# A graph layer with seven-product block sums: packed weight loads, a later start of the sums, and a reordered last block

**Trace summary.** How to read it: one execution, slowest core, us unless ns; L and a number is a source line. 1 busy time by engine, 2 the same in 40 slices (tenths; PEclk the granted TensorE clock), 3 DMA queues, 4 the chain that set the end, 5 groups by cost and what they waited for, 6 DMA issues and landing times.

```text
span 296.3 us, 4017 instructions
## 1 busy us (share of the span) xinstructions
PE 272.2 (92%) x1498; PEld 164.5 (55%) x1498; DVE 229.1 (77%) x406; ACT 175.7 (59%) x144; POOL 63.4 (21%) x166
## 2 busy tenths in 40 slices
PE   6889899999997899999999999999999999999910
PEld 6776368668765584444444444444444444588900
DVE  3656786687384599699968999986999997699926
ACT  2347859667648785678668656776567655871000
POOL 2467576755200020000110000001000010101100
PEclk9999799999999999999999999999999999999985
DMA  7995330331330779999999999999999999961122
GB/s 229 414 418 218 142 142 13 132 142 18 126 142 2 283 254 375 356 424 421 420 424 405 418 421 410 394 382 401 370 426 407 409 398 396 399 239 69 39 73 71
DMA packets 15652, 83.13 MB, mean 281 GB/s; under 512 B 2384, under 2 KB 3920, under 8 KB 7440
## 3 DMA queue, kind: packets, MB, share of 16 engines
q1 hardware_dynamic: 12736, 73.15, 63.0%
q0 software_dynamic: 2896, 9.72, 8.6%
HBM read 78.65 MB, written 4.21 MB: 280 GB/s over the span
## 4 chain that ended last, share of the span: by engine, by line
PE 53%; DVE 19%; ACT 11%; POOL 6%; DMA 5%; issue 4%; SPq 1%; DVEq 0%; ACTq 0%
PE bank L701 48%; ACT mask L390 4%; ACT xs L358 3%; DMA mask<-w_comb 2%; ACT ops L374 2%; PE bank L680 2%; PE bank L665 2%; DVE h_t L464 2%; ACT xs L379 2%; DMA rd_dram<-rdeg 2%; DVE mask L486 2%; DVE mask L489 1%; DVE mask L491 1%; DVE mask L487 1%; DVE moments L431 1%
## 5 line engine op out<-in xcount | busy, mean ns | idle before, releaser
L701 PE MATMUL bank<-mask,ops 128*128 128x512 f16 (+1 forms) x896 | 170.3, 352 | 0.0
L390 ACT ACTIVATE mask<-raw,steep_bias 128x2048 f16<-128x2048 int32 x64 | 125.5, 1997 | 45.1 <-PE bank L701 34.4
L701 PEld LDWEIGHTS bank<-mask,ops 128*128 128x128 f16 x896 | 87.4, 98 | 81.1
L665 PE MATMUL bank<-h_t,w_all 128*128 128x512 f32 x64 | 30.9, 628 | 4.9 <-ACT parts L368 4.9
L656 PE MATMUL bank<-w_all,h_t 128*128 128x256 f32 x128 | 29.0, 380 | 0.9 <-DVE h_t L464 0.9
L348 POOL DMA_DIRECT2D out<-parts x16 | 8.7, 545 | 98.2 <-DVE parts L566 98.2
L486 DVE TENSOR_TENSOR mask<-mask 128x1024 f16<-128x1024 f16 x32 | 21.9, 685 | 10.0 <-ACT mask L390 10.0
L480 DVE TENSOR_TENSOR ops<-parts,ops 128x1792 f16<-128x1792 f32 x8 | 16.2, 2025 | 16.4 <-ACT ops L374 16.4
L656 PEld LDWEIGHTS bank<-w_all,h_t 128*128 128x128 f32 x128 | 23.8, 190 | 4.9 <-issue 1.9
L358 ACT ACTIVATE xs<-xs,shift,rstd 128x256 f32<-128x256 f32 x32 | 16.6, 589 | 16.5 <-POOL shift L314 16.5
L680 PE MATMUL bank<-mask,ops 128*128 128x256 f16 x224 | 25.8, 273 | 0.5 <-DVE mask L489 0.5
(11 more groups left out here) (99 smaller groups left out, 192.0 us busy)
## 6 DMA issues: line engine op xcount, KB each, us to landing
raw<-adj_t SPq DMA_DIRECT2D x64, 1024.0 KB, 7.9
xs<-x_nat SPq DMA_DIRECT2D x8, 512.0 KB, 9.9
parts<-x_t POOLq DMA_DIRECT2D x3, 1024.0 KB, 7.9
out<-parts POOLq DMA_DIRECT2D x12, 256.0 KB, 6.5
h_t<-rd_dram POOLq DMA_DIRECT2D x3, 512.0 KB, 8.5
mask<-w_comb SPq DMA_DIRECT2D x2, 256.0 KB, 5.8
parts<-x_t POOLq DMA_DIRECT2D x1, 512.0 KB, 8.3
h_t<-x_t POOLq DMA_DIRECT2D x1, 512.0 KB, 11.3
```

The source lines that it names most:

```text
L390: nc.scalar.activation(mask[:, u % RING, A11:A22 + 1, s * COLS:(s + 1) * COLS], raw[:, step % RAWS, :].rearrange("p (q n) -> p q n", q=4), ...
L665: last = nc.tensor.matmul(turn_bank(6 * g + 6 + half)[:, :], ws[:, c, half * P:(half + 1) * P], h_t[:, g % 2, c, :], start=(c == 0), stop= ...
L701: last = nc.tensor.matmul(product_out(b, p), ops[:, o, t, part, :], mask[:, u % RING, slot, left:left + WIDTHS[b]], start=(t == 0 and part ...
```

**Timings so far.**

| stretch, us | PE busy | VectorE busy | ScalarE busy | granted clock |
|---|---|---|---|---|
| 0 to 10 | 6.63 | 4.53 | 1.49 | 1.00 |
| 10 to 20 | 8.89 | 5.47 | 5.21 | 1.00 |
| 30 to 40 | 8.90 | 6.50 | 8.82 | 0.83 |
| 90 to 100 | 6.78 | 3.85 | 8.04 | 1.00 |
| 140 to 200 | 60.00 | 53.58 | 39.96 | 1.00 |
| 275 to 280 | 5.00 | 4.69 | 0.37 | 1.00 |
| 280 to 285 | 2.27 | 3.19 | 0.00 | 1.00 |
| 285 to 290 | 0.00 | 1.29 | 0.00 | 0.74 |

**Reference program.**

```python
# x: 4096 x 256 float32; adj: 4096 x 4096 int32 of 0 and 1; weights 256 x 256, W_comb 512 x 256
h = maximum(layernorm(x), 0)
mask = (adj > 0).astype(x.dtype)
deg = sum(mask, axis=1, keepdims=True)
agg = mask @ h / maximum(deg, 1.0)
self_f = h @ W_self + b_self
nb_f = agg @ W_nb + b_nb
out = x + relu(concatenate([self_f, nb_f], axis=-1) @ W_comb + b_comb)
```

**Modification.** The head: the weights come in two packed arrays on ScalarE's DMA queue, the first four groups of x go out first on the other; ScalarE takes the absolute value of the folded weight and the first group's transposed copies; the first z precedes the bias matmuls; `sum_group` runs three groups behind z instead of two, with conversions and mask sums (`a_side`) placed to suit, and VectorE makes a group's operands before it copies the next group's transposes. The middle: the degrees of a block are summed ahead of the products of its last unit. The tail: the last two units go product by product, each quarter of the last block is finished as soon as its combination is there, and 1/deg is spread over the partitions by a matmul of ones with diagonals that ScalarE makes, instead of the trip through DRAM.

```diff
+LAG = 3
+CONVERSIONS = ((), (0,), (1,), (2,), (3, 4), (5,), (6, 7), (8, 9))
+SUMS = {2: 0, 4: 1, 5: 2}
...
-        rdeg_last = xs[:, 0, 0:COLS].rearrange("p (e n) -> p e n", e=2)
+        spread = xs[:, 0, 0:COLS]
...
-            wc_dram = w_comb.rearrange("(c p) n -> p c n", p=P)
-            load_x(0)
-            sp.dma_start(wn_t, w_nb_t.rearrange("(c p) n -> p c n", p=P)).then_inc(wn_landed, 16)
-            sp.dma_start(wc[:, KC:2 * KC, :], wc_dram[:, KC:2 * KC, :]).then_inc(wn_landed, 16)
-            load_x(1)
-            sp.dma_start(ws_t, w_self_t.rearrange("(c p) n -> p c n", p=P)).then_inc(ws_landed, 16)
-            sp.dma_start(wc[:, 0:KC, :], wc_dram[:, 0:KC, :]).then_inc(ws_landed, 16)
-            sp.dma_start(b_cols[:, :], b_hidden).then_inc(biases_landed, 16)
-            sp.dma_start(b_comb_cols[:, :], b_comb).then_inc(biases_landed, 16)
-            load_x(2)
+            for g in range(4):
+                load_x(g)
             load_raw(0)
-            load_x(3)
+            load_x(4)
             load_raw(1)
-            load_x(4)
+            load_x(5)
             load_raw(2)
-            load_x(5)
+            load_x(6)
             load_raw(3)
-            load_x(6)
             load_x(7)
             for step in range(RAWS, 2 * UNITS):
                 load_raw(step)
-            b = BLOCKS - 1
-            sp.wait_ge(rdeg_ready, BLOCKS)
-            sp.dma_start(rd_dram[b, 0:2 * HALF].rearrange("(e p c) -> p e c", e=2, p=P),
-                         rdeg[:, 0:4].rearrange("p (e c) -> p e c", e=2)).then_inc(rd_last_stored, 16)
-            sp.wait_ge(rd_last_stored, 16)
-            sp.dma_start(rdeg_last.rearrange("p e n -> p (e n)"),
-                         rd_dram[b:b + 1, 0:2 * HALF].broadcast_to([P, 2 * HALF])).then_inc(rd_last_landed, 16)
-            for k, (side, half) in enumerate(QUARTERS):
-                sp.wait_ge(out_ready, 4 * b + k + 1)
-                sp.dma_start(out[:, half, side, x_cols(b)], x_out(b)[:, half, side, :]).then_inc(stored_last, 16)
-            sp.wait_ge(stored_last, 64)
+            for b in (BLOCKS - 2, BLOCKS - 1):
+                for k, (side, half) in enumerate(QUARTERS):
+                    sp.wait_ge(out_ready, 4 * b + k + 1)
+                    sp.dma_start(out[:, half, side, x_cols(b)], x_out(b)[:, half, side, :]).then_inc(stored_last, 16)
+            sp.wait_ge(stored_last, 128)
...
-                pool.wait_ge(stored, 64 * (b + 1))
                 if b < BLOCKS - 2:
+                    for k, (side, half) in enumerate(QUARTERS):
+                        pool.wait_ge(out_ready, 4 * b + k + 1)
+                        pool.dma_start(out[:, half, side, x_cols(b)], x_out(b)[:, half, side, :]).then_inc(stored, 16)
+                    pool.wait_ge(stored, 64 * (b + 1))
...
+            act.dma_start(near, w_near).then_inc(near_landed, 16)
+            act.dma_start(own_w, w_own).then_inc(own_landed, 16)
             act.wait_ge(steep_ready, 1)
             nc.scalar.activation(bias[:, 0:1], steep_bias[:], ACT.Sigmoid)
+            act.wait_ge(wn_folded, 1)
+            nc.scalar.activation(abs_wn.rearrange("p c n -> p (c n)"), ps_wn[:, :], ACT.Abs).then_inc(abs_ready, 1)
+            normalise(0)
             act.wait_ge(ws_folded, 1)
             nc.scalar.copy(ws.rearrange("p c n -> p (c n)"), ps_ws[:, :]).then_inc(ws_ready, 1)
-            normalise(0)
+            for c in range(KC):
+                act.wait_ge(ht_in_psum, c + 1)
+                nc.scalar.copy(h_t[:, 0, c, :], turn_bank(c)[:, :]).then_inc(ht_ready, 1)
             normalise(1)
+            take_z(0)
             act.wait_ge(cols_ready, 2)
-            for g in range(GROUPS):
+            take_s(0)
+            normalise(2)
+            take_high(0)
+            for g in range(1, GROUPS):
                 take_z(g)
                 if g + 2 < GROUPS:
                     normalise(g + 2)
                 take_high(g)
                 take_s(g)
-                if g < 6:
-                    convert(g)
-                else:
-                    convert(2 * g - 6)
-                    convert(2 * g - 5)
+                for step in CONVERSIONS[g]:
+                    convert(step)
             for u in range(FIRST[1] + 1, UNITS):
                 convert(2 * u)
                 convert(2 * u + 1)
                 for b in range(BLOCKS - 1):
                     if u == FIRST[b + 1] + 1 and b == 0 or u == FIRST[b + 1] and b > 0:
                         take_p1(b)
+            act.wait_ge(rdeg_ready, BLOCKS)
+            act.wait_ge(zero_ready, 1)
+            act.wait_ge(ident_ready, 1)
+            act.wait_ge(pre_ready, 4)
+            for c in range(4):
+                last = nc.scalar.activation(spread[:, c * P:(c + 1) * P], ident[:], ACT.Relu, bias=zero_col[:, 0:1], scale=rdeg[:, c:c + 1])
+            last.then_inc(diag_ready, 1)
             take_p1(BLOCKS - 1)
...
-                    dve.wait_ge(rd_last_landed, 16)
+                    dve.wait_ge(rd_last_ready, 1)
...
-            dve.wait_ge(wn_folded, 1)
-            nc.vector.tensor_scalar(abs_wn.rearrange("p c n -> p (c n)").bitcast(I32), ps_wn[:, :].bitcast(I32),
-                                    MAGNITUDE, None, ALU.bitwise_and).then_inc(abs_ready, 1)
...
-            take_ht(0)
+            take_moments(2)
             dve.wait_ge(cols_summed, 1)
-            nc.vector.tensor_tensor(bias[:], ps_cols[:, 0:2], b_comb_cols[:], ALU.add).then_inc(cols_ready, 1)
+            nc.vector.tensor_tensor(bias[:], ps_cols[:, 0:2], b_comb_cols, ALU.add).then_inc(cols_ready, 1)
             nc.vector.tensor_copy(unscale_col[:, :], ps_cols[:, 2:3]).then_inc(cols_ready, 1)
-            take_moments(2)
             for g in range(GROUPS):
-                if g >= 2 and g % 2 == 0:
-                    a_side(g // 2 - 1)
+                b_side(g)
                 if g + 1 < GROUPS:
                     take_ht(g + 1)
-                b_side(g)
+                else:
+                    a_side(3)
                 if g + 3 < GROUPS:
                     take_moments(g + 3)
                 take_low(g)
-            a_side(3)
+                if g in SUMS:
+                    a_side(SUMS[g])
             for u in range(FIRST[1], UNITS):
                 a_side(u)
                 for b in range(BLOCKS - 1):
                     if u == FIRST[b + 1]:
                         degree(b)
-                        combine(b)
+                        combine_shared(b)
+                        combine_11(b)
+                        combine_21(b)
+                        combine_12(b)
                     for k in range(4):
-                        if u == (LAST[b] + 4 + k if b < BLOCKS - 2 else LAST[b] + 3 + k // 2):
+                        if b < BLOCKS - 2 and u == LAST[b] + 4 + k:
                             add_self(b, k)
                             finish(b, k)
+                if u == UNITS - 2:
+                    add_self(BLOCKS - 2, 0)
+                    finish(BLOCKS - 2, 0)
+            add_self(BLOCKS - 2, 1)
+            finish(BLOCKS - 2, 1)
             b = BLOCKS - 1
             degree(b)
-            combine(b)
-            for k in range(4):
-                add_self(b, k)
-                finish(b, k)
+            for k in range(2, 4):
+                add_self(BLOCKS - 2, k)
+                finish(BLOCKS - 2, k)
+            combine_shared(b)
+            add_self(b, 0)
+            finish(b, 0)
+            combine_11(b)
+            add_self(b, 1)
+            finish(b, 1)
+            combine_21(b)
+            add_self(b, 2)
+            finish(b, 2)
+            combine_12(b)
+            add_self(b, 3)
+            finish(b, 3)
...
+            def transpose_first():
+                for k in range(4):
+                    s, side = k // 2, k % 2
+                    q = 2 * side + s
+                    pe.wait_ge(h_ready, k + 1)
+                    for c in range(KC):
+                        last = nc.tensor.transpose(turn_bank(c)[:, q * P:(q + 1) * P],
+                                                   xs[:, 0, k * D + c * P:k * D + (c + 1) * P], ident[:])
+                        if k == 3:
+                            last.then_inc(ht_in_psum, 1)
...
+                if g == 0:
+                    pe.wait_ge(cols_ready, 2)
+                    pe.wait_ge(s_ready, 2)
...
+            pe.wait_ge(near_landed, 16)
             for c in range(KC):
-                last = fold(wn_t, KC, ps_wn, c)
+                last = fold(wn_t, wc_near, ps_wn, c)
             last.then_inc(wn_folded, 1)
-            pe.wait_ge(ws_landed, 2 * 16)
-            for c in range(KC):
-                last = fold(ws_t, 0, ps_ws, c)
-            last.then_inc(ws_folded, 1)
             pe.wait_ge(abs_ready, 1)
             for c in range(KC):
                 last = nc.tensor.matmul(ps_colsum[:, 0:D], ones[:], abs_wn[:, c, :], start=(c == 0), stop=(c == KC - 1))
             last.then_inc(colsum_ready, 1)
```

(208 more changed lines are left out.)

29 lines of the change are left out of this document (13 added, 16 removed).

**Estimate beforehand.** TensorE was taken to bound the kernel from about 111 to 282 us, leaving gains only before and after: 300.99 - 6.8 (head) - 5.0 (tail) = 289.2 us, put at 290.4 for likely new waits, range 286.5 to 295.5.

**After the run.** New time over old: 0.968, so faster.

The changed kernel takes 291.60 us (median, 291.45 to 291.78) against 301.08 us for the kernel before timed beside it (300.48 to 302.3): a ratio of 0.968, 95% interval 0.965 to 0.971, 9.5 us less. The profiled execution took 291.64 us, its span is 289.8 us.

What follows compares the result with a forecast made beforehand.

Steps and rivals of the forecast that it cites:

- new waits: Head, first three groups: new waits are likely, so the forecast was put at 290.4 us instead of the summed 289.2.
- VectorE's queue as the end of the tail: Tail: VectorE's own queue, not TensorE, ends last, at 289.2 us, 291.3 with the store against 296.3: 5.0 us less.
- The matmul removes the trip: Tail: the matmul removes the round trip of 1/deg through DRAM, for which VectorE idles 5.14 us.
- The head, 6.8 us: Ahead of TensorE's full stretch from about 111 us: earlier start, shorter ScalarE wait and small gaps save 6.8 us.
- an earlier start: Head: packed weights on another queue and ScalarE's work bring z forward about 2.5 us; 3.1 us kept when sums begin.
- the wait ahead of the last s product: Head, last group: VectorE prepares t operands before the masks, so ScalarE reaches the last z copy sooner: 3.2 us saved.
- small gaps: Head: about 0.5 us saved from small gaps.

**Why the prediction was right in total and wrong about the head.**

The time forecast was 290.4 us with a range of 286.5 to 295.5; 291.6 us were measured. The forecast took 5.0 us off in the tail and 6.8 in the head and gave 1.2 back for new waits. The main cause of the gain is the tail, with the degrees of a block summed earlier: from the first product of the 28 units behind the head (the first long product) to VectorE's last operation the profiled execution of the kernel before took 183.06 us and that of the changed one 177.76, 5.3 us less. With only these two parts changed it took 177.75 and, timed, 294.97 us against 299.53. The total came out within 1.2 us partly by luck: the head gave much less than forecast, and part of the difference was made up by a loss of the kernel before that no row of its first profile showed.

Some words that the steps use: in the head the rows come in 8 groups, z and s are the two float32 products of a group, and a sum is the group's share of the first block's mask product. The last block is finished in four quarters, each scaled by 1/deg, where deg counts the ones in a row of the mask.

- **VectorE's queue as the end of the tail, 5.0 us less: right in mechanism, and in size with a term it hadn't.** The forecast put VectorE's end at 289.2 us without any help from the head; it came at 287.70 with 1.2 us of help in this pair of traces. Of the 5.3 us, 0.7 by the trace belong to the early degrees, which the forecast didn't count, so the tail's own part is 4.6. TensorE was to end near 284, hidden, and ended at 282.58.
- **"The matmul removes the trip": right, but the matmul is not what takes away most of the 5.1 us wait.** With 1/deg of the last block sent through DRAM again and all else kept, VectorE waited 1.73 us for it, and the kernel took 294.01 us. The new order computes 1/deg ahead of the last two quarters of the block before (in the changed kernel ready at 274.48 us, used at 280.49), and most of a trip that took 7.7 us (276.19 to 283.88 in that variant) fits in between. By the medians the new order and the early degrees without the matmul are worth 4.2 us (298.19 with only the head changed, 294.01 with all but the matmul), and the matmul on top of them 2.4. By the traces it is 2.4 and 2.9 us, and 3.6 and 1.7 if a second wait of that one execution, for the block before, is set aside. So that the order brings more than the matmul is likely and not settled. The matmul with the old order was not tried.
- **Left out: the degrees summed ahead of a block's last unit.** In the kernel before, VectorE waits 2.39 us at the border of the last block until TensorE has summed the old counts; after, it doesn't. With the late degrees alone put back the kernel took 293.22 us, 1.6 more; the trace puts 0.7 us to them. Of the 2.39 us, 1.5 were still there when VectorE had made the last masks and counts, and 0.73 of these went into a new wait for the last block's degrees.
- **The head, 6.8 us: the term that failed, at 1.2 us in the pair of traces and about 2 over all of them.** With the head alone changed the kernel took 298.19 us against 299.95. The forecast kept 3.1 us of an earlier start, 3.2 of the wait ahead of the last s product and 0.5 of small gaps. The first z did come 2.4 us earlier (14.17 against 16.59), but 1.2 of that only moved bias products from ahead of it to behind it: the second z is 1.2 us earlier. The third z is 4.0 us earlier (32.35 against 36.33), since the wait of 1.7 us for ScalarE and the slow s product of 5.40 us behind it don't stand ahead of it any more; they came back one group later (39.25 us), and the fourth z is 2.7 us earlier (44.49 against 47.15) with the first sum, of 3.1 us, not yet done. So none of the lead was left there. Of the 3.2 us at the last group 1.23 stayed, with small new waits (0.32 and 0.41 us) ahead of it. The waits of TensorE that the timelines show between the first z and the first long product add up to 5.6 us before and 4.9 after. A term was booked for each wait that the new order takes away, and only 1.2 us for where new ones would rise. The chain of waits of the changed kernel shows what paces the groups. Its columns are start us, us, and what; `moments` are the sums from which a group's mean and variance are made:

```profile
42.47 1.32 DVE moments L440 x4
43.86 0.20 POOL mean_sum L281
...
52.66 0.21 POOL shift L308
...
53.40 1.57 ACT xs L353 x3
54.97 1.57 ACT ops L368
56.54 1.16 ACT xs L373 x2
57.70 1.89 ACT mask L384
59.59 0.96 ACT parts L362 x2
...
63.33 1.32 DVE moments L440 x4
```

  From the moments of one group to those of the group after next it takes 20.9 us (42.47 to 63.33): about 9 us of small GpSimd operations, 7 of ScalarE, 4 of VectorE. That is 10.4 us a group, and TensorE's own work in a group with a sum is 10.8 us (44.49 to 55.31 us, one z to the next). The loop is about as long as TensorE's work, and in the early groups, which have no sum of 3.1 us beside them, it is longer: z to z takes 9.1 and 12.1 us there (23.21, 32.35, 44.49 us). Moving a sum did nothing to the time: with the sums two groups behind z again the kernel took 291.64 us, and its waits add up to 4.9 us too. That this loop is the reason is read from the chain and not shown; shortening it was not tried.
- **What the sum had not foreseen, about 2 us in the head's favour.** The kernel before is usually slower than its first profile. Profiled again it took 300.04 us: behind the same wait of 3.22 us at the last group TensorE's granted clock was at 0.50 instead of 1.00, and the product took 6.57 us instead of 3.70. The changed kernel waits 1.23 us there, its product took 3.70, and its four runs lie within 0.3 us of each other, where those of the kernel before spread over 4 us and more in the two later series. The old head was traced three times, with a wait of 3.1 to 3.2 us at this place, and the clock fell behind it in two of them; the new head was traced five times, with waits of up to 2.03 us there, and it fell in none. That the shorter wait is what keeps the clock up is likely and not shown. This made up for part of the head's missing gain.

The sum as measured: 5.3 us in the tail with the early degrees, 1.2 us in the head, 1.9 us of lowered clock (one execution against another), 8.4 of 9.5 us. The last 1.1 us are not accounted for: in the later series the kernel before took 299.95 and 299.53 us instead of 301.08, and no profile caught it above 300.04.

**What to carry to other kernels.**

Where several engines take turns around a group of work, find the length of the whole loop before booking gains from single waits: where it was as long as the busiest engine's own work, as here, a reordering moved the waits and left most of their sum. In a tail, ask which queue ends last and what its first operation needs: computing that small result earlier (here 1/deg) can hide most of a slow transfer, and a faster way to carry it is then worth only what is left of the wait. And a kernel whose runs spread should be profiled twice before its waits are priced.

**What the runs showed of the hardware that I had not expected.**

- At the last group's s product, the same wait of TensorE of 3.22 us was followed by half clock (0.50 from the product's start at 97.36 us to 103.00) in one execution and by none in another; a third, of 3.13 us, by a product of 5.10 us instead of 3.70. Behind waits of 1.22 to 2.03 us at this place, in four traces, no lowered clock followed. Early in the kernel it did: in six of the eight traces one s product behind a wait of 1.7 to 2.2 us took 5.2 to 5.4 us instead of 3.7, and in the other two that product took 3.7 behind the same wait, but the first z took 5.3 and 5.4 us instead of 3.7. Each execution paid for one early stretch at half clock, at one of two places.
- The small GpSimd operations (128x4 elements) vary: `var_eps` took 0.21 us in one group and 1.93 in another in the chain of the changed kernel. With 18 of them in a row on the path, they make up the 9 us, of which the first `guess` took 1.05 us or more in the groups looked at.
